# A fused attention and feed-forward kernel: half products for one projection, another form of the gate, and new orders of the units

**Profile.** One profiled execution on the slowest core, in us unless ns is written; L12 is line 12 of the kernel. 1 busy time (PEld: TensorE's weight loads), 2 busy tenths in 40 slices (PEclk: granted clock), 3 DMA queues, 4 the chain that ended last, 5 costly groups with the idle time before them and its releaser, 6 DMA issues.

```text
span 1564.9 us, 31932 instructions
## 1 busy us (share of the span) xinstructions
PE 1438.7 (92%) x13468; PEld 895.3 (57%) x13468; DVE 1068.0 (68%) x2178; ACT 577.7 (37%) x1009; POOL 437.8 (28%) x467
## 2 busy tenths in 40 slices
PE   7559999999999999999999999999999999998678
PEld 3326665666656666665666566566656666564333
DVE  5456777777777777777767777777777777775435
ACT  2333434434334334344343333343343333343221
POOL 1012233233333232333233332232332333322111
PEclk9779999999999999999999999999999999999769
DMA  9523333333323333333233233333333233335410
GB/s 351 197 84 122 136 136 129 107 110 124 120 98 129 136 135 136 135 136 122 91 121 133 100 113 135 136 136 136 135 131 107 102 129 114 103 130 234 142 56 20
DMA packets 38653, 201.32 MB, mean 129 GB/s; under 512 B 5096, under 2 KB 5992, under 8 KB 28400
## 3 DMA queue, kind: packets, MB, share of 16 engines
q1 hardware_dynamic: 37792, 199.19, 35.1%
q10 hardware_dynamic: 720, 0.10, 0.0%
HBM read 182.24 MB, written 17.04 MB: 127 GB/s over the span
## 4 chain that ended last, share of the span: by engine, by line
PE 46%; DVE 27%; issue 10%; POOL 9%; ACT 8%; DMA 0%; DVEq 0%; POOLq 0%; SPq 0%; ACTq 0%
POOL rstd L520 8%; PE ps_a L1370 8%; DVE stats L940 7%; PE ps_t L1362 4%; PE ps_a L1404 4%; PE ps_a L1461 4%; PE ps_v L1381 4%; PE ps_t L1381 3%; ACT L709 2%; DVE rows L953 2%; PE ps_a L1426 2%; PE ps_t L1494 2%; DVE mv L941 2%; PE ps_a L1416 2%; PE ps_a L1381 2%
## 5 line engine op out<-in xcount | busy, mean ns | idle before, releaser
L520 POOL TENSOR_TENSOR rstd<-var,mhalf 128x1 f32<-128x1 f32 x224 | 169.9, 759 | 547.4 <-DVE var L942 547.4
L529 POOL TENSOR_TENSOR act_l<-act_t,act_h 128x512 f16<-128x512 f32 (+1 forms) x132 | 148.8, 1127 | 281.7 <-ACT act_t L641 281.7
L633 ACT ACTIVATE act_h<-ps_t,scale 128x512 f16<-128x512 f32 (+1 forms) x110 | 71.2, 647 | 154.6 <-PE ps_t L1362 154.6
L529 POOL TENSOR_TENSOR last_slot<-last_slot 128x512 f16<-128x512 f32 (+1 forms) x60 | 67.8, 1130 | 121.8 <-ACT last_slot L641 121.8
L1362 PE MATMUL ps_t<-ident,rows 128*128 128x128 f32 x352 | 57.2, 286 | 32.1 <-DVE rows L946 29.4
L1370 PE MATMUL ps_a<-wproj,act_t 128*128 128x512 f32 x176 | 84.1, 623 | 0.7 <-ACT act_t L705 0.7
L1370 PE MATMUL ps_a<-wcv,act_t 128*128 128x512 f32 x176 | 79.3, 593 | 0.3 <-ACT act_t L647 0.3
L940 DVE BATCH_NORM_STATS2 stats<-rows 128x6 f32<-128x512 f32 x110 | 76.4, 695 | 3.8
L656 ACT ACTIVATE p_n<-rows,ntop 128x128 f32<-128x128 f32 x22 | 8.8, 401 | 179.1 <-DVE ntop L979 179.1
L641 ACT ACTIVATE act_t<-ps_t,scale 128x512 f32<-128x512 f32 (+1 forms) x110 | 70.8, 644 | 0.0
L1381 PE MATMUL ps_a<-w_parts,act_h 128*128 128x512 f16 x264 | 66.7, 390 | 2.1 <-ACT act_h L633 2.1
(11 more groups left out here) (358 smaller groups left out, 3315.5 us busy)
## 6 DMA issues: line engine op xcount, KB each, us to landing
ctx_t<-in_ctx_t SPq DMA_DIRECT2D x32, 2056.0 KB, 8.5
ctx_n<-in_ctx_n SPq DMA_DIRECT2D x32, 2048.0 KB
ctx_last<-in_ctx_last SPq DMA_DIRECT2D x32, 256.0 KB
x_in<-in_x SPq DMA_DIRECT2D x22, 256.0 KB, 9.7
x_scratch<-rows SPq DMA_DIRECT2D x22, 256.0 KB, 9.0
out<-rows SPq DMA_DIRECT2D x22, 256.0 KB, 2.2
wattn<-in_ew SPq DMA_DIRECT2D x6, 512.0 KB, 8.9
out<-last_slot SPq DMA_DIRECT2D x11, 256.0 KB, 2.3
```

The source lines that it names most:

```text
L520: nc.gpsimd.tensor_tensor(rstd[s][:], var[s][:], mhalf[:], ALU.pow).then_inc(rstd_ready[s], 1)
L529: nc.gpsimd.tensor_tensor(act_l[s][:, chunks], act_t[s][:, chunks], act_h[s][:, chunks], ALU.subtract).then_inc(act_l_ready[s], 1)
L633: nc.scalar.activation(act_h[s][:, 0:width // P].rearrange("p c r -> p (c r)"), bank[s][:, 0:width], ACT.Copy, scale=scale[:, k:k + 1]).th ...
```

**Starting point.**

- median of 3 runs (lowest, highest): 1565.94 us (1562.63, 1568.02)
- the profiled execution's own time: 1566.84 us
- its span in the profile: 1564.9 us
- mean granted clock of TensorE: 0.969
- PE busy: 1438.7 us, 92%
- DVE busy: 1068.0 us, 68%
- ACT busy: 577.7 us, 37%
- POOL busy: 437.8 us, 28%

**Task.**

```python
# first: causal self attention, cross attention on the context, a hidden layer (three layer norms)
x = x + xattn(layernorm(x), context)
# second: 16 heads of 32, softmax, times a matrix of decays, and the output projection
x = x + attn(layernorm(x))
#   q, k, v = split(x @ W_attn); y = (softmax(mask(q k^T / sqrt(hd))) * decay) @ v
#   return y @ W_proj                                 (512 x 512)
# third: feed-forward, H = 256, and eight experts for the rows that the indices name
x = x + ffn(layernorm(x))
#   x1 = x @ sw1.T + sb1;  x2 = x @ sw2.T + sb2
#   out = _ln(silu(x1) * x2, s_ln_g, s_ln_b) @ sw3.T + sb3
#   the rows named get a weighted sum of out and of the chosen expert's result instead
```

**Modification.** The heads' output projection becomes a half product like the others. Its weight is loaded, measured, scaled and split in preparatory units (`set_wproj`, `set_17`), in the third group of scales; ScalarE writes the heads' result twice, as float16 and as float32, both scaled; GpSimd forms the remainder (`remainder(5)`), and TensorE makes 8 and then 4 float16 products instead of 4 float32 ones. The gate's silu, u times sigmoid(u), is computed as (tanh(u/2) + 1) times u/2: ScalarE's function is Tanh instead of Silu, and VectorE has one operation more of 256 columns, in its unit `ffn_in`. In the loop over the experts the first gate is computed ahead of the copy of the coefficients, still by Silu. The lists of all four engines are written anew: among others, the preparation of the later weights moves from iteration 0 to iteration 1 on ScalarE and VectorE, `turn_z` and `turn_pc` stand with smaller lags on TensorE, `silu` and `x2_norm` with larger ones on VectorE. Counts of semaphores follow.

```diff
@@ ORDER @@
-    "pe": [(2, "set_21"), (2, "project_k_l"), (3, "turn_z"), (1, "turn_pc"), (2, "project_q_l"), (3, "ffn_out"),
-        (3, "ffn_out_l"), (3, "first_rows"), (1, "context_mix"), (2, "head_scores"), (2, "project_v"), (1, "turn_w"),
-        (0, "set_01"), (0, "set_02"), (0, "set_03"), (0, "turn_xn"), (2, "set_22"), (0, "set_04"), (0, "set_05"),
-        (0, "set_06"), (2, "project_v_l"), (1, "context_out"), (0, "project_self"), (0, "project_self_l"),
-        (0, "set_07"), (0, "set_08"), (0, "set_09"), (2, "head_mix"), (0, "self_scores"), (0, "set_10"),
-        (0, "set_11"), (0, "value_self"), (0, "value_self_l"), (0, "turn_p"), (1, "turn_h2"), (0, "self_mix"),
-        (2, "project_out"), (1, "hidden"), (1, "hidden_l"), (0, "turn_h"), (2, "turn_x2n"), (0, "project_query"),
-        (0, "project_query_l"), (2, "ffn_in"), (0, "context_scores"), (0, "set_12"), (0, "set_13"), (1, "turn_x1n"),
-        (2, "set_23"), (2, "ffn_in_l"), (1, "project_k"), (1, "project_q")],
-    "dve": [(2, "set_21"), (1, "context_total"), (2, "project_k"), (3, "ffn_out"), (0, "xn_moments"), (0, "set_01"),
-        (0, "set_02"), (1, "context_mix"), (0, "turn_xn"), (0, "set_03"), (0, "set_04"), (0, "set_05"),
-        (2, "head_scores"), (2, "set_22"), (2, "head_total"), (2, "head_weights"), (0, "project_self"),
-        (0, "set_06"), (0, "set_07"), (0, "set_08"), (1, "context_out"), (0, "self_scores"), (0, "set_09"),
-        (0, "set_10"), (0, "set_11"), (1, "context_norm"), (0, "self_mix"), (0, "self_norm"), (0, "set_12"),
-        (2, "project_out"), (2, "x2_norm"), (1, "hidden"), (1, "out_norm"), (1, "x1_norm"), (2, "set_23"),
-        (2, "ffn_in"), (0, "context_scores"), (0, "set_13"), (0, "set_14"), (0, "set_15"), (0, "set_16"),
-        (0, "set_18"), (0, "set_19"), (0, "set_20"), (2, "silu"), (2, "z_norm"), (2, "first_rows")],
-    "act": [(3, "ffn_in"), (1, "context_scores"), (3, "turn_z"), (3, "turn_z_t"), (3, "first_rows"), (1, "turn_pc"),
-        (2, "project_k"), (2, "project_q"), (1, "turn_w"), (2, "head_scores"), (2, "project_v"), (0, "turn_xn"),
-        (0, "turn_xn_t"), (0, "set_1"), (0, "set_2"), (0, "set_3"), (0, "set_4"), (0, "self_scores"), (0, "set_5"),
-        (0, "value_self"), (0, "turn_p"), (0, "set_6"), (0, "set_7"), (0, "set_8"), (2, "head_mix"), (1, "turn_h2"),
-        (1, "turn_h2_t"), (0, "turn_h"), (0, "turn_h_t"), (0, "set_9"), (2, "turn_x2n"), (0, "project_query"),
-        (2, "turn_x2n_t"), (1, "turn_x1n"), (1, "turn_x1n_t"), (0, "set_w12"), (0, "set_w3"), (0, "set_wk"),
-        (0, "set_wq"), (0, "set_wv")],
-    "pool": [(3, "turn_z"), (0, "xn_moments"), (2, "head_scores"), (0, "turn_xn"), (0, "set_1"), (1, "context_out"),
-        (1, "turn_h2"), (1, "set_2"), (0, "self_mix"), (2, "project_out"), (0, "turn_h"), (1, "hidden"),
-        (2, "turn_x2n"), (1, "out_norm"), (1, "turn_x1n"), (2, "silu"), (2, "first_rows")],
+    "pe": [(0, "set_01"), (0, "set_02"), (3, "ffn_out"), (3, "ffn_out_l"), (3, "first_rows"), (2, "project_q_l"),
+        (1, "context_mix"), (0, "set_03"), (0, "set_04"), (2, "head_scores"), (0, "turn_xn"), (0, "set_05"),
+        (0, "set_06"), (2, "project_v"), (0, "project_self"), (1, "turn_w"), (0, "project_self_l"), (0, "set_07"),
+        (1, "context_out"), (2, "project_v_l"), (0, "set_08"), (0, "set_09"), (0, "self_scores"), (0, "value_self"),
+        (0, "value_self_l"), (0, "turn_p"), (2, "head_mix"), (0, "set_10"), (2, "set_22"), (1, "turn_h2"),
+        (0, "self_mix"), (2, "project_out"), (0, "set_11"), (2, "project_out_l"), (1, "hidden"), (1, "hidden_l"),
+        (1, "set_21"), (0, "turn_h"), (2, "turn_x2n"), (0, "project_query"), (2, "set_23"), (0, "project_query_l"),
+        (2, "ffn_in"), (0, "context_scores"), (2, "ffn_in_l"), (0, "set_12"), (1, "turn_x1n"), (1, "project_k"),
+        (1, "project_q"), (0, "set_13"), (2, "turn_z"), (1, "project_k_l"), (0, "turn_pc")],
+    "dve": [(2, "set_20"), (3, "x2_norm"), (2, "hidden"), (0, "set_01"), (2, "out_norm"), (1, "set_12"),
+        (2, "x1_norm"), (1, "set_13"), (3, "ffn_in"), (2, "set_21"), (1, "set_14"), (3, "silu"),
+        (1, "context_scores"), (3, "z_norm"), (3, "first_rows"), (1, "set_15"), (2, "project_k"), (3, "ffn_out"),
+        (0, "xn_moments"), (0, "turn_xn"), (0, "set_02"), (0, "set_03"), (0, "set_04"), (3, "set_23"), (1, "set_16"),
+        (0, "set_05"), (2, "head_scores"), (1, "set_17"), (1, "context_mix"), (1, "context_total"),
+        (2, "head_total"), (0, "set_06"), (1, "set_18"), (2, "head_weights"), (1, "set_19"), (0, "project_self"),
+        (0, "set_07"), (1, "context_out"), (0, "self_scores"), (0, "set_08"), (1, "context_norm"), (2, "set_22"),
+        (0, "self_mix"), (0, "set_09"), (2, "project_out"), (0, "self_norm"), (0, "set_10"), (0, "set_11")],
+    "act": [(1, "set_w12"), (0, "set_1"), (3, "turn_x2n_t"), (2, "turn_x1n"), (3, "ffn_in"), (2, "turn_x1n_t"),
+        (1, "context_scores"), (3, "turn_z"), (3, "turn_z_t"), (3, "first_rows"), (1, "turn_pc"), (2, "project_k"),
+        (1, "set_w3"), (1, "set_wproj"), (2, "project_q"), (0, "turn_xn"), (0, "set_2"), (0, "turn_xn_t"),
+        (1, "set_wk"), (1, "set_wq"), (0, "set_3"), (2, "head_scores"), (0, "set_4"), (1, "turn_w"), (0, "set_5"),
+        (1, "set_wv"), (2, "project_v"), (0, "self_scores"), (0, "value_self"), (0, "turn_p"), (2, "head_mix"),
+        (2, "head_mix_t"), (0, "set_6"), (0, "set_7"), (0, "set_8"), (1, "turn_h2_t"), (1, "turn_h2"), (0, "turn_h"),
+        (0, "turn_h_t"), (2, "turn_x2n"), (0, "set_9"), (0, "project_query")],
+    "pool": [(3, "silu"), (3, "first_rows"), (3, "turn_z"), (0, "xn_moments"), (0, "turn_xn"), (2, "head_scores"),
+        (1, "context_out"), (2, "head_mix"), (1, "set_1"), (0, "self_mix"), (1, "turn_h2"), (2, "project_out"),
+        (0, "turn_h"), (1, "hidden"), (1, "set_2"), (2, "turn_x2n"), (1, "out_norm"), (1, "turn_x1n")],
 }
 STEPS = {"xn_moments": 2, "self_scores": 2, "self_mix": 5, "context_scores": 1, "context_out": 4, "hidden": 5,
-         "out_norm": 3, "head_scores": 2, "head_total": 1, "head_weights": 1, "project_out": 2, "silu": 4, "ffn_out": 1}
+         "out_norm": 3, "head_scores": 2, "head_total": 1, "head_weights": 1, "project_out": 2, "ffn_in": 1, "silu": 4, "ffn_out": 1}
 
@@ loads @@
                         sp.dma_start(w12_f, a["w12"]).then_inc(wffn_loaded, 16)
+                        sp.dma_start(wproj_f, a["wproj"]).then_inc(wffn_loaded, 16)
                         sp.dma_start(w3_f, a["w3"]).then_inc(wffn_loaded, 16)
-                        for name, dst in (("mask_head", mask_head), ("decay", decay), ("wcv", wcv), ("wproj", wproj)):
+                        for name, dst in (("mask_head", mask_head), ("decay", decay), ("wcv", wcv)):
                             sp.dma_start(dst[:], a[name]).then_inc(late_loaded, 16)
@@ pool @@
-                        pool.wait_ge(act_h_ready[s], 6 * r + n)
-                        pool.wait_ge(act_t_ready[s], 7 * r + (n if n < 3 else n + 1))
+                        pool.wait_ge(act_h_ready[s], 7 * r + n)
+                        pool.wait_ge(act_t_ready[s], 8 * r + (n if n < 3 else n + 1))
...
-                    "turn_x1n": remainder(4), "turn_x2n": remainder(5), "turn_z": remainder(6, H),
+                    "turn_x1n": remainder(4), "turn_x2n": remainder(6), "head_mix": remainder(5), "turn_z": remainder(7, H),
@@ act @@
-                            act.wait_ge(low_made, LOW_W3)
+                            act.wait_ge(low_made, LOW_WPROJ)
...
-                    nc.scalar.copy(act_t[s][:].rearrange("p c r -> p (c r)"), ps_t[s][:]).then_inc(y_ready[s], 1)
+                    nc.scalar.activation(act_h[s][:].rearrange("p c r -> p (c r)"), ps_t[s][:], ACT.Copy,
+                                         scale=scale[:, K_Y:K_Y + 1]).then_inc(act_h_ready[s], 1)
+
+                def head_mix_t(s, r, tile):
+                    act.wait_ge(y_done[s], r + 1)
+                    nc.scalar.activation(act_t[s][:].rearrange("p c r -> p (c r)"), ps_t[s][:], ACT.Copy,
+                                         scale=scale[:, K_Y:K_Y + 1]).then_inc(act_t_ready[s], 1)
 
                 def ffn_in(s, r, tile):
                     act.wait_ge(u_ready[s], r + 1)
-                    nc.scalar.activation(v_n[s][:, 0:H], rows2[s][:, 0:H], ACT.Silu).then_inc(gate_ready[s], 1)
+                    nc.scalar.activation(v_n[s][:, 0:H], rows2[s][:, 0:H], ACT.Tanh, scale=0.5).then_inc(gate_ready[s], 1)
 
                 def first_rows(s, r, tile):
...
+                    gated(i, 0)
                     act.wait_ge(coef_turned, i + 1)
                     nc.scalar.copy(coef_t[:], ps_gate[0:NE, P:2 * P]).then_inc(coef_t_ready, 1)
-                    gated(i, 0)
@@ dve @@
-                        dve.wait_ge(wffn_loaded, 32)
+                        dve.wait_ge(wffn_loaded, 48)
                         largest(PK_W12, flat(w12_f))
-                        largest(PK_W3, flat(w3_f)).then_inc(peaks_ready, 1)
```

(82 more changed lines are left out.)

**Forecast.** The prediction took TensorE's work plus about 3% idle time to bound the kernel. It summed 1566 - 22 (product) - 4 (orders, steady part) - 6 (start) = 1534 us, with a range of 1512 to 1554 us.

**Effect.** The edit saved 4.2% of the run time.

The kernel after takes 1498.8 us (median of 4 runs, 1496.37 to 1503.21) beside 1566.15 us for the kernel before: a ratio of 0.9576, with a 95% interval of 0.9544 to 0.9608. That is 67 us less; 1534 us with a range of 1512 to 1554 had been forecast.

The account below looks back on a forecast made before the run.

Parts of the forecast that it names:

- TensorE bounds the kernel: Steady part, 600 to 1000 us: TensorE busy 386.98 of 400 us, so a tile costs its work plus about 3% idle.
- The product saves 0.69 us of TensorE per tile: Heads' output projection on TensorE: 3.60 us as float32 against 2.91 us as half product, 22 us over 32 tiles.
- Sparing ScalarE its changes of table hardly matters: Gate on ScalarE: Tanh may spare table changes, but ScalarE isn't the limit; no saving was put in the sum.
- The orders give 4 us back in the steady part and 6 us at the start: TensorE's idle time: 4 us back of at most 13 us in 400; 6 us at the start, net of the weight's split.
- leave the drain as it is: End of the kernel: the forecast left the drain unchanged, with no term for it in the sum.
- The other side: TensorE's in-order list: waits 1 us more per tile, 32 us against 22 saved, ending at 1576 us; chance of slower 0.06.

**Why the forecast was right in its direction and wrong in its size.**

**Main cause.** The change saves 67 us because the gate and the product each take a term off the period of a tile (the time from one tile to the next), in orders that let both reach TensorE. With the new orders kept, going back to Silu alone costs 46 us (1544.86 us against 1498.8), and going back to the float32 projection alone 25 us (1523.64 us). The new orders alone take 1565.59 us, a ratio of 1.0002 to the kernel before. Per tile the steady part adds up: 43.86 us with the new orders alone, 1.37 us less by the gate, 0.80 us less by the product, and 41.69 us with both. The new orders by themselves make the start and the end 34 us shorter and the 29 steady tiles 29 us longer; against the kernel before, the whole change leaves 21 us saved at the start, 34 us in the steady tiles and 10 us at the end.

- *TensorE bounds the kernel, as it is busy for 97% of the steady part, so that a tile costs its work plus some idle time.* This didn't hold for the kernel before. There a tile's 42.86 us were a loop: TensorE up to the self mix, then norm after norm on VectorE and GpSimd, then the gate; the projection lay beside it. The half product alone, in the old orders with the new units beside their neighbours, took 0.69 us of work off TensorE and made the kernel 24 us slower (1590.31 us): GpSimd's new remainder stood in the loop ahead of the power (-1/2, of the variance) of a norm, and the loop grew by 0.6 us per tile.
- *The product saves 0.69 us of TensorE per tile, 22 us in all.* Right for the new orders, which the change has: 25 us and 0.80 us per tile with Tanh, 21 us and 0.79 us per tile with Silu.
- *Sparing ScalarE its changes of table hardly matters, as ScalarE isn't the limit.* This is the step that failed: the sum has nothing for it. It is the largest term, 46 us (42 us with the float32 projection), though ScalarE was busy for only 40% of the steady part before. The trace of before had 37 loads of 1.28 us from 400 to 1200 us, two per tile, but ScalarE was judged by its share and not by where the loads stand. In the new orders one stands ahead of the gate and of a copy that TensorE waits for: two waits of 0.43 and 0.58 us per tile, which are gone with Tanh. With the gate by Tanh alone, in the old orders, the kernel took 1573.03 us, 11 us more than before: there the load had a second way of nearly the same length beside it, and VectorE's added operation stood on that one. It took 1.20 us there, beside a GpSimd remainder, and takes 0.43 us in the new orders, where it meets none; no run moved it alone. So the worth of the gate is 46 us or -11 us by the orders.
- *The orders give 4 us back in the steady part and 6 us at the start, and leave the drain as it is.* Wrong in all three sizes. Alone they took 24 us off the time up to the third tile and 10 us off the part behind the last one, and they added 29 us to the 29 tiles between (43.86 instead of 42.86 us per tile). With the product and Tanh the start is 21 us shorter. The fill was under-read: TensorE's waits of 12.6 and 6.8 us were in the rows, and TensorE's busy time from 60 to 120 us rose from 31.97 to 43.45 us, at a granted clock of 0.87 instead of 0.73. Of the drain's 10 us, 3.7 us are TensorE's waits for z of the experts, 4.4 us before and 0.7 us after; they are 0.7 us with the new orders alone, too, which have the first expert gate earlier. Which unit's place brings the rest of it and the fill wasn't tried.
- *The other side: new orders leave TensorE waiting 1 us more per tile.* The new orders alone do just that, by 1.00 us per tile, and the other two parts then take 2.17 us off. With 41.69 us against 42.86 us per tile it didn't come true for the whole change.

The Trainium skill's page "ScalarE: Activation LUTs", section "Table sets: the hidden batching unit", puts exp and tanh into one set. The trace agrees: 37 loads from 400 to 1200 us with Silu, none with Tanh. The same page of the Trainium skill, section "What ACT_TABLE_LOAD costs", gives 1283 ns for a load and some 1380 ns for a drain beside it. The trace agrees with the first (mean 1283 ns) and shows no drain at this place: the load starts 0.01 us behind the copy's end, and the activation 0.01 us behind the load's. The measurement decides: 1.28 us for a load, in orders where two of them per tile were worth 1.37 us.

What stays open: whether another placing in the old orders would have kept the product's 22 us, or a gain of the gate. One other place for the product's new units was tried and took 1683.24 us. And putting TensorE's old list alone into the kernel after took 1660.64 us, so that the lists can't be judged one by one.

**What to carry to other kernels.**

Cost a change of table, a copy or an added operation by its place in the loop from one tile to the next, not by its engine's busy share: at 40% busy, two loads of 1.28 us were worth 1.37 us of every 42 us tile. Look, too, at what GpSimd does beside an added VectorE operation: the same one took 0.43 us in one place and 1.20 us in another. Read the period from an instruction that each tile has once, since busy shares are the same at 42.86 us and at 41.69 us. Where engines run in fixed lists, time a change together with lists made for it: the same edit was worth 46 us in one set of lists and cost 11 us in another, and lists that save nothing alone can be what lets the others save.

**What the runs showed of the hardware.**

- A table load costs its 1.28 us and nothing more that shows: copy, load and activation follow one another within 0.03 us. Without the load, the second activation starts 0.1 us before the first one's end (607.30 beside 606.71 + 0.69), so that a load also takes away that overlap.
- An operation on VectorE was held up by one on GpSimd. In the kernel with Tanh in the old orders, the added operation (128x256, float32, two inputs) started 0.24 us into a GpSimd remainder of 1.16 us in 28 of its 32 times and took 1.19 to 1.20 us each time, ending 0.28 us behind the remainder; once it started 0.49 us into it and took 0.95 us. Where it met no remainder, or only its last 0.07 us, it took 0.43 us, as it did all 32 times in the kernel after. Once VectorE started first, by 0.04 us: its operation took 0.43 us, and the remainder 1.39 us.
- The busy time of an instruction on TensorE isn't the same in all orders. From 400 to 1200 us the float32 product of the self mix shows 645 ns an instruction in the old orders and 594 ns in the new ones, and a transpose of p 329 ns and 273 to 278 ns, with Silu and with Tanh alike. Both wait for results of ScalarE, and in the old orders a short idle time stands ahead of them. That is a part of why busy time per tile fell by 1.12 us (773.7 / 800 x 42.86 = 41.45, then 773.9 / 800 x 41.69 = 40.33) where the product took 0.69 us off; the rest of that difference isn't traced.
- The granted clock (1.00 is 2.4 GHz; a mean below it has a part at 1.2 GHz) was 1.00 from 400 to 1200 us in the kernel after, with TensorE busy for 773.9 us, and 1.00 with half products and Tanh in the old orders (1601.01 us), with 738.8 us busy. It was 0.95 with the product's units placed otherwise in the old orders (1683.24 us), with 728.3 us, and 0.98 with TensorE's old list in the kernel after (1660.64 us), with 728.8 us, so that the sum of busy time alone doesn't set it. What does isn't shown here.
